# The routing stage's LayerNorm root moved from GpSimd to VectorE, and a second bank for the shared product

## The chip, the cores and the metric

The kernel runs on one core of a Trainium2 chip. A core has five engines with a queue of instructions each: TensorE (PE in the profile; PEld is its weight load), VectorE (DVE), ScalarE (ACT), GpSimd (POOL) and SyncE (SP). Each works through its queue in order and waits on semaphores for the others. The metric is the device time of one execution in microseconds (us). A measured kernel is shown by the median of its runs, and one execution of it is recorded as a profile, with the time of every instruction.

## The reference, cut to what matters

32 graphs of 256 nodes with 128 features go through four layers: a graph layer, a routed feed-forward layer, an attention layer and a layer of experts, each as `x = x + layer(layernorm(x))`. The change lies in the last one:

```python
def _layernorm(x, axis=-1, eps=1e-05):
    m = jnp.mean(x, axis=axis, keepdims=True)
    v = jnp.var(x, axis=axis, keepdims=True)
    return (x - m) / jnp.sqrt(v + eps)
...
def _L1_ffn_ref(x, Wr, W1s, b1s, W2s, b2s, W1p, b1p, W2p, b2p):
    B, S, D, F, E, K = (8, 1024, 128, 512, 8, 2)
    gelu = lambda t: jax.nn.gelu(t, approximate=False)
    shared = gelu(x @ W1s + b1s) @ W2s + b2s
    rw = jax.nn.softmax(x @ Wr, axis=-1)
    topw, topi = jax.lax.top_k(rw, K)
    ...
    priv = jnp.einsum('bsef,efd->bsed', h, W2p) + b2p
    routed = jnp.einsum('bsed,bse->bsd', priv, mask)
    return shared + routed
```

Every one of the 8192 rows is normalised, goes through the shared network, and goes to the two of eight experts with the largest logits.

## The kernel before, in words

`program` runs the stages one after another, each a block with one queue per engine and a barrier at its end: `gnn0`, `ffn0`, `gnn1`, then `route`, `experts` and `combine`. `X` holds all rows on chip throughout. `route` (from line 1022) is the stage of the change. It computes the shared network and adds it into `X`, chooses two experts for each row, and scatters the normalised rows into one region for each expert of the table `rows_in` in main memory; `experts` starts by reading that table.

`route` is a software pipeline over the 32 graphs. `sweep4` writes an engine's `body` out once for each of the first iterations, then as a loop of four iterations, then once for each of the last. In iteration i, `at(lag)` is graph i - lag, so work on eight graphs is in flight, and the order of the statements in `body` is the order of the queue. Nothing is scheduled beyond that. For each graph, an iteration holds:

- VectorE: `bn_stats` (line 1244) and `bn_aggr` (line 1287) give mean and variance in `d_mv` (lag 0); `d_xn` (line 1270) is the normalised graph (lag 4); `max`, `max_index` and so on give the two experts up to `d_hot` and `d_both` (line 1277, lag 6); from the counts `d_pc` come ranks, and `d_row` (line 1259), the row numbers for the scatter (lag 7); line 1216 adds the shared product `d_py` into `X` (lag 8); line 1282 writes a row's target into the payload `d_pay`.
- TensorE, in this order: the counts `d_pc` (lines 1359 and 1360, lag 7, which wait for `d_both`), the transpose `d_px` (lag 5), the router's logits `d_pr` (line 1371, lag 6), the shared product `d_py` (line 1378, lag 7), the hidden layer `d_ph` (line 1385, lag 6).
- ScalarE: copies of `d_px` and of `d_xn` into the payload, and the gelu into `d_hT` (line 1341), which `d_py` waits for.
- GpSimd: for lag 7 a small step `d_waited` (line 1169, which waits for payload and row numbers) and four indirect scatters (line 1173). The payload has four buffers, so a scatter may be up to about three graphs late before others wait for it.

The root of the variance is taken for four graphs at once, 8 columns, in `d_rstd`. In every fourth iteration GpSimd, after its four scatters, adds the epsilon (line 1179, `d_ve`) and raises the result to the power -0.5 (line 1182); in the next iteration `d_xn` of the first of those graphs waits for it (semaphore `scale`). After the first root GpSimd also makes the constants of `late_constants`, the largest a memset of `d_padding` (line 1157).

The product `d_py` has one bank, so in each iteration TensorE's `d_py` waits until the add of the graph before into `X` has read it (semaphore `added`); that add itself waits for the logits of its iteration.

Of the kernel before, what the change touches and what calls it, by code (L numbers as in the profile page):

```python
# [84 lines left out]
def phase(g):  # L85
    return g[2]
# [935 lines left out]
def route(nc, outer, X, ident, mhalf, lneps, weights, slot_e, slot_row, rows_in, route_weights, weights_in, expert_weights, expert_weights_in, d):  # L1022


    with ExitStack() as ctx:
# [24 lines left out]
        ve = sb("d_ve", [P, GRAPHS // 2, 2, TILES])  # L1050
# [31 lines left out]
        p_y = bank("d_py")  # L1082
# [7 lines left out]
        scale = sem("d_scale")  # L1090
        normed = sem("d_normed")
# [24 lines left out]
        with nc.Block() as block:  # L1116
# [18 lines left out]
            def _(pool):  # L1135
# [26 lines left out]
                def body(at):  # L1162
                    if g := at(7):
                        pool.wait_ge(payload, count(g, 2))
                        pool.wait_ge(packed, count(g, 2))
                        pool.wait_ge(placed, count(g, 8))

                        pool.wait_ge(relay, count(g, 1, back=2))
                        pool.tensor_tensor(waited[par(g)][:, :], ident[:, 0:1], ident[:, 0:1], ALU.mult).then_inc(relay, 1)
                        for t in range(TILES):  # L1170
                            for k in range(CHOICES):
                                n = t * CHOICES + k
                                pool.indirect_dma_start(  # L1173
                                    out=rows_in, out_offset=bass.IndirectOffsetOnAxis(ap=row[phase(g)][:, n:n + 1], axis=0),
                                    in_=pay[k][phase(g)][:, t, :], in_offset=None).then_inc(scattered[phase(g)], 16)
                    if (g := at(0)) and phase(g) == 3:
                        four = bass.ds(2 * fours(g), 2)
                        pool.wait_ge(stats, count(g, 4))
                        pool.tensor_tensor(ve[:, four, :, :].rearrange("p a b t -> p (a b t)"),
                                           mv[:, :, :, :].rearrange("p q t s -> p (q t) s")[:, :, 1], lneps[:, :], ALU.add).then_inc(scale, 1)  # L1180
                        pool.wait_ge(scale, 2 * fours(g) + 1)
                        pool.tensor_tensor(rstd[:, four, :, :].rearrange("p a b t -> p (a b t)"), ve[:, four, :, :].rearrange("p a b t -> p (a b t)"),
                                           mhalf[:, :], ALU.pow).then_inc(scale, 1)
                        if isinstance(fours(g), int) and fours(g) == 0:
                            late_constants()
# [6 lines left out]
            def _(dve):  # L1192
                dve.wait_ge(weights_in, 16 * 5)
                b2e = expert_weights[3]

                def body(at):
# [9 lines left out]
                    if g := g4:  # L1206
                        dve.wait_ge(counted, count(g, 1))
                        dve.tensor_tensor(carry1[par(g)][:, :], carry[par(g)][:, :], p_c[:, 64:64 + EXPERTS], ALU.add).then_inc(placed, 1)
                        dve.tensor_tensor(rank[par(g)][:, :, :].rearrange("p t e -> p (t e)"), p_c[:, 0:TILES * EXPERTS],
                                               start8[:, :, :].rearrange("p t e -> p (t e)"), ALU.add).then_inc(placed, 1)  # L1210
                    if g := at(8):
                        x = graph_rows(X, g)
                        dve.wait_ge(product, count(g, 1))
                        if g3:
                            dve.wait_ge(logits, count(g3, 1))
                        dve.tensor_tensor(x, x, p_y[:, 0:NODES], ALU.add).then_inc(added, 1)
                    elif g3:
                        dve.wait_ge(logits, count(g3, 1))
                    if g := g3:
                        for t in range(TILES):  # L1220
                            dve.max(best[par(g)][:, t, :], p_r[:, t * EXPERTS:(t + 1) * EXPERTS]).then_inc(picked, 1)
                    if g := g4:
                        a, b = par(g), 1 - par(g)
                        dve.wait_ge(placed, count(g, 8, 2))
                        dve.tensor_tensor(carry[b][:, :], carry1[a][:, :], p_c[:, 64 + EXPERTS:64 + 2 * EXPERTS], ALU.add).then_inc(placed, 1)
                        dve.tensor_tensor(rank[a][:, 0, :], rank[a][:, 0, :], carry[a][:, :], ALU.add).then_inc(placed, 1)
                        dve.tensor_tensor(rank[a][:, 1, :], rank[a][:, 1, :], carry1[a][:, :], ALU.add).then_inc(placed, 1)
                    if g := g3:
                        dve.wait_ge(picked, count(g, 8, 2))
                        dve.tensor_tensor(gap[par(g)][:, :], best[par(g)][:, :, 0], best[par(g)][:, :, 1], ALU.subtract).then_inc(picked, 1)  # L1230
                        for t in range(TILES):
                            dve.max_index(besti[par(g)][:, t, :], best[par(g)][:, t, :], p_r[:, t * EXPERTS:(t + 1) * EXPERTS]).then_inc(picked, 1)
                    if g := g4:
                        a = par(g)
                        dve.wait_ge(placed, count(g, 8, 5))
                        dve.tensor_tensor(chosen[a][:, :, :, :], hot[a][:, :, :, :],
                                               rank[a][:, :, :].unsqueeze(2).to_broadcast([P, TILES, CHOICES, EXPERTS]), ALU.mult).then_inc(placed, 1)
                    if g := g3:
                        dve.wait_ge(picked, count(g, 8, 5))
                        dve.tensor_copy(bestf[par(g)][:, :, :], besti[par(g)][:, :, 0:CHOICES]).then_inc(picked, 1)  # L1240
                    if g := g0:
                        x = graph_rows(X, g)
                        for t in range(TILES):
                            dve.bn_stats(st[par(g)][:, t, :], x[:, t * D:(t + 1) * D]).then_inc(stats, 1)
                    if g := g4:
                        a = par(g)
                        dve.wait_ge(placed, count(g, 8, 6))
                        dve.tensor_reduce(rowf[a][:, :], chosen[a][:, :, :, :].rearrange("p t k e -> p (t k) e"), AX.X, ALU.add).then_inc(placed, 1)
                    if g := g3:
# [5 lines left out]
                                               ALU.is_equal).then_inc(picked, 1)  # L1255
                    if g := g4:
# [5 lines left out]
                        for k, sign in ((0, 0.5), (1, -0.5)):  # L1262
                            dve.tensor_scalar(one_of(weights, g, slice(k * TILES, k * TILES + TILES)), th[a][:, :], sign, 0.5, ALU.mult, ALU.add).then_inc(weighed, 1)
                    if g := at(4):
                        x = graph_rows(X, g)
                        dve.wait_ge(scale, 2 * fours(g) + 2)
# [83 lines left out]
            def _(pe):  # L1350
# [3 lines left out]
                def body(at):  # L1354
# [18 lines left out]
                    if g := at(7):  # L1373
                        pe.wait_ge(gelu, count(g, 4))
                        pe.wait_ge(added, count(g, 1, back=1))
                        for t in range(TILES):
                            for f in range(4):
                                mm = nc.tensor.matmul(p_y[:, t * D:(t + 1) * D], hT[par(g)][:, f, t * P:(t + 1) * P], W2[:, f, :],
# [405 lines left out]
```

## Time and profile before

| | us |
|---|---|
| Median of 3 runs (1666.51 to 1670.59) | 1666.63 |
| The profiled execution | 1667.06 |
| its span, first to last instruction | 1665.40 |
| TensorE busy in the span | 1374.2 (83%) |
| VectorE busy | 1120.6 (67%) |
| ScalarE busy | 971.5 (58%) |
| GpSimd busy | 560.3 (34%) |

The span is what the trace covers; 1.66 us of the profiled execution lie around it. Busy shares are means over stages with different limits, so they say nothing about one stage. The views used below are the groups of instructions by line (busy time, mean duration of one, and idle time of the engine just before them), the table of waits, the timeline of one engine or all (start and duration in us from the span's start, and in square brackets how long the engine had been idle and what released it), and a table of stretches with busy times and the clock granted to TensorE (1.00 is 2.4 GHz, 0.50 is 1.2 GHz; a value between is a mean over the stretch).

### The profile page before, as it was taken

Reading aid. Unit: us, or ns where it says so; the run is one execution under the profiler, and the core shown is the slowest. Engines: PE = TensorE matmul, PEld = TensorE weight load, DVE = VectorE, ACT = ScalarE, POOL = GpSimd, SP = SyncE. Lnnn points to the kernel's source line nnn. Section 1 sums busy time; section 2 is a strip of 40 time slices with the busy share of each in tenths; the row PEclk is TensorE's granted clock in tenths of the full one; section 3 lists DMA queues with packets and bytes.
Section 4 is the critical chain, followed back from the end, with each engine's and each line's share of the span. In section 5 each row is a group of like instructions: output and inputs, shape, how many; then the busy total and the mean of one; then the engine's idle time right before and its main releaser. Section 6 shows DMA issues by size and latency. Waiting matters only on the chain. (4 is left out here: it accounts for less than half of the span.)

```text
span 1665.4 us, 40034 instructions
## 1 busy us (share of the span) xinstructions
PE 1374.2 (83%) x9480; PEld 1186.3 (71%) x9481; DVE 1120.6 (67%) x4532; ACT 971.5 (58%) x2389; POOL 560.3 (34%) x877
## 2 busy tenths in 40 slices
PE   2999979998478888888888888878888499999950
PEld 1777779998257766767676777767777489999950
DVE  3999856665478888888888888866655444444425
ACT  1666646664277777777777777744444244444433
POOL 3887621111211111111111100017767545555540
PEclk9999989999589999999999999979998899999985
DMA  7322110000100000000000000033111322222239
GB/s 215 101 89 88 63 30 1 0 0 1 43 15 15 15 15 16 14 15 14 15 14 15 14 15 15 2 127 70 44 41 40 67 64 70 71 70 71 70 85 252
DMA packets 94616, 82.57 MB, mean 50 GB/s; under 512 B 11062, under 2 KB 79030, under 8 KB 94390
## 3 DMA queue, kind: packets, MB, share of 16 engines
q1 hardware_dynamic: 75302, 57.71, 12.4%
q0 software_dynamic: 8704, 17.91, 3.4%
q10 hardware_dynamic: 10512, 5.90, 1.4%
q8 instruction: 30, 0.49, 0.1%
q14 instruction: 68, 0.56, 0.1%
HBM read 56.50 MB, written 24.20 MB: 48 GB/s over the span
## 5 line engine op out<-in xcount | busy, mean ns | idle before, releaser
L880 PE MATMUL c_po<-c_V,c_ET 128*128 128x129 f32 x2048 | 279.9, 280 | 86.0 <-DVE c_z L685 83.6
L880 PEld LDWEIGHTS c_po<-c_V,c_ET 128*128 128x128 f32 x2048 | 249.4, 191 | 109.2 <-DVE c_z L685 67.7
L787 ACT ACTIVATE c_E<-c_L,c_shift 128x256 f32<-128x256 f32 x512 | 234.1, 511 | 1.4 <-DVE c_shift L740 1.4
L774 ACT COPY c_ET<-c_pe 128x512 f32<-128x512 f32 x256 | 149.3, 584 | 145.0 <-PE c_pe L103 143.7
L1514 ACT ACTIVATE e_hT<-e_ph,e_b 128x256 f32<-128x256 f32 x288 | 120.8, 471 | 170.1 <-PE e_ph L1544 168.6
L652 DVE CUSTOM_DVE_ANT_0 c_L<-c_pk,c_mask 128x256 f32<-128x256 f32 x512 | 208.5, 410 | 13.7 <-PE c_pk L838 13.7
L659 DVE SCALAR_TENSOR_TENSOR c_L<-c_L 128x512 f32<-128x512 f32 x256 | 175.3, 685 | 7.7 <-PE c_pk L838 3.3
L749 POOL TENSOR_TENSOR c_ve<-c_mv,lneps 128x2 f32<-128x2 f32 x32 | 16.3, 510 | 475.7 <-DVE c_mv L731 475.7
L1496 POOL DMA_INDIRECT rows_out<-e_y,e_to x144 | 140.4, 975 | 57.2 <-issue 57.2
L685 DVE SCALAR_TENSOR_TENSOR c_z<-c_po,c_inv,c_z 128x128 f32<-128x128 f32 x448 | 155.3, 347 | 2.2
L103 PEld LDWEIGHTS c_pe<-ident,c_E 128*128 128x128 f32 x1024 | 123.7, 142 | 45.8 <-issue 41.0
L103 PE MATMUL c_pe<-ident,c_E 128*128 128x128 f32 x1024 | 153.7, 273 | 0.0
L1536 PE MATMUL e_py<-e_W,e_hT 128*128 x1152 | 140.6, 275 | 0.5 <-issue 0.4
L1173 POOL DMA_INDIRECT rows_in<-d_pay,d_row x128 | 126.3, 987 | 38.6 <-issue 32.5
L1544 PE MATMUL e_ph<-e_xT,e_W_here 128*128 128x256 f32 x576 | 138.4, 384 | 0.0
L1536 PEld LDWEIGHTS e_py<-e_W,e_hT 128*128 128x128 f32 x1152 | 134.5, 192 | 1.0 <-issue 0.9
L848 PE MATMUL c_pv<-c_values_w,c_fT 128*128 128x512 f32 x256 | 134.1, 606 | 0.4 <-ACT c_V L780 0.4
L500 PEld LDWEIGHTS b_py<-b_hT,b_W_here 128*128 128x128 f32 x1024 | 120.6, 194 | 3.6 <-issue 2.0
L500 PE MATMUL b_py<-b_hT,b_W_here 128*128 128x128 f32 x1024 | 121.0, 277 | 1.4 <-issue 1.4
L838 PE MATMUL c_pk<-c_head_keys,c_queriesT 128*128 128x256 bf16 x512 | 100.6, 280 | 24.3 <-DMA c_queriesT<-c_qkT 16.5
L469 ACT ACTIVATE b_hT<-b_py,biases 128x128 f32<-128x128 f32 x256 | 80.2, 364 | 61.0 <-PE b_py L500 48.6
L1544 PEld LDWEIGHTS e_ph<-e_xT,e_W_here 128*128 128x128 f32 x576 | 105.5, 193 | 11.6
(220 smaller groups left out, 2626.0 us busy)
## 6 DMA issues: line engine op xcount, KB each, us to landing
e_xg<-rows_in SPq DMA_DIRECT2D x72, 129.0 KB
a_AT<-in_adjT SPq DMA_DIRECT2D x32, 256.0 KB, 2.7
WC<-in_WrT SPq DMA_DIRECT2D x32, 256.0 KB, 2.8
c_AN<-in_adj SPq DMA_DIRECT2D x32, 256.0 KB, 2.7
f_y<-rows_out SPq DMA_DIRECT2D x16, 512.0 KB, 6.1
X<-in_x SPq DMA_DIRECT2D x8, 512.0 KB, 7.3
c_head_keys<-c_qkT SPq DMA_DIRECT2D x256, 1.5 KB
out<-X ACTq DMA_DIRECT2D x8, 512.0 KB, 4.4
```

The source lines that it names most:

```text
L103: return nc.tensor.transpose(out, in_, ident)
L500: mm = nc.tensor.matmul(p_y[l][:, (2 * k + t) * P:(2 * k + t + 1) * P], W_here[l][par(g)][:, t, m * HID + k * P:m * HID + (k + 1) * P], hT ...
L652: dve.tensor_tensor_reduce(L[par(g)][:, t, h, :], p_k[h % 2][:, t * NODES:(t + 1) * NODES], mask[par(g)][:, t, :], 1.0, -3.4e38, ALU.add, ...
L659: dve.scalar_tensor_tensor(out=e, in0=e, scalar=LEAK, in1=e, op0=ALU.mult, op1=ALU.max).then_inc(leaky, 1)
L685: dve.scalar_tensor_tensor(out=z[par(g)][:, t * D:(t + 1) * D], in0=p_o[i % 2][:, c:c + D], scalar=inv[par(g)][:, n:n + 1], in1=base, op0= ...
L774: act.copy(ET[w % 2][:, :], p_e[w % 2][:, :]).then_inc(e_sb, 1)
L787: act.activation(E[par(g)][:, t, h, :], L[par(g)][:, t, h, :], ACT.Exp, bias=shift[par(g)][:, n:n + 1]).then_inc(exped, 1)
L848: nc.tensor.matmul(p_v[:, :], fT[phase(g)][:, (u // 2) * P:(u // 2 + 1) * P], values_w[:, (u % 2) * 512:(u % 2 + 1) * 512], start=True, st ...
L880: mm = nc.tensor.matmul(p_o[i % 2][:, c:c + D + 1], ET[w % 2][:, (2 * k + m) * P:(2 * k + m + 1) * P], V[par(g)][:, m, n % HEADS, :], star ...
L1496: pool.indirect_dma_start(out=rows_out, out_offset=bass.IndirectOffsetOnAxis(ap=to2[par(s)][:, t:t + 1], axis=0), in_=y[par(s)][:, t, :], ...
L1536: mm = nc.tensor.matmul(p_y[par(s)][:, t * D:(t + 1) * D], hT[par(s)][:, f, t * P:(t + 1) * P], one(W2[:, bass.ds(e, 1), f * D:(f + 1) * D ...
L1544: mm = nc.tensor.matmul(p_h[par(s)][f // 2][:, (f % 2) * NODES:(f % 2 + 1) * NODES], W1_here[par(s)][:, f * P:(f + 1) * P], xT[par(s)][:, ...
```

## The change

GpSimd no longer computes the root. Its addition and power are gone, and `late_constants` follows in its queue without a wait. VectorE computes the root of the same eight columns with 13 instructions (`root(g, k)`, k from 0 to 12): the sum with epsilon, a first guess by a shift and a subtraction on the bits, a factor, and three Newton steps of three instructions. They are spread over the body between its other statements; each waits on `scale` for the one before. They run in the iteration in which `d_xn` of the first of the four graphs stands, one after the iteration of the fourth graph's statistics, so one iteration in four has them.

`d_py` has two banks, used in turn, and TensorE's product waits for the add of two graphs before instead of one.

```diff
-        ve = sb("d_ve", [P, GRAPHS // 2, 2, TILES])
+        ve = sb("d_ve", [P, 4 * TILES])
...
-        p_y = bank("d_py")
+        p_y = [bank("d_py0"), bank("d_py1")]
...
+        ROOT = 4 + 3 * 3
...
-                    if (g := at(0)) and phase(g) == 3:
-                        four = bass.ds(2 * fours(g), 2)
-                        pool.wait_ge(stats, count(g, 4))
-                        pool.tensor_tensor(ve[:, four, :, :].rearrange("p a b t -> p (a b t)"),
-                                           mv[:, :, :, :].rearrange("p q t s -> p (q t) s")[:, :, 1], lneps[:, :], ALU.add).then_inc(scale, 1)
-                        pool.wait_ge(scale, 2 * fours(g) + 1)
-                        pool.tensor_tensor(rstd[:, four, :, :].rearrange("p a b t -> p (a b t)"), ve[:, four, :, :].rearrange("p a b t -> p (a b t)"),
-                                           mhalf[:, :], ALU.pow).then_inc(scale, 1)
-                        if isinstance(fours(g), int) and fours(g) == 0:
-                            late_constants()
+                    if (g := at(3)) and isinstance(fours(g), int) and number(g) == 0:
+                        late_constants()
...
+                def root(g, k):
+
+                    if not g or phase(g) != 3:
+                        return
+                    last = k == ROOT - 1
+                    out = rstd[:, bass.ds(2 * fours(g), 2), :, :].rearrange("p a b t -> p (a b t)") if last else guess[:, :]
+                    if k:
+                        dve.wait_ge(scale, ROOT * fours(g) + k)
+                    else:
+                        dve.wait_ge(stats, count(g, 4))
+                    if k == 0:
+                        ins = dve.tensor_scalar(ve[:, :], mv[:, :, :, :].rearrange("p q t s -> p (q t) s")[:, :, 1], LN_EPS, None, ALU.add)
+                    elif k == 1:
+                        ins = dve.tensor_scalar(halved[:, :], ve[:, :].bitcast(I32), 1, None, ALU.logical_shift_right)
+                    elif k == 2:
+                        ins = dve.tensor_scalar(guess[:, :].bitcast(I32), halved[:, :], -1.0, float(0x5F3759DF), ALU.mult, ALU.add)
+                    elif k == 3:
+                        ins = dve.tensor_scalar(minus_half[:, :], ve[:, :], -0.5, None, ALU.mult)
+                    elif k % 3 == 1:
+                        ins = dve.tensor_tensor(square[:, :], guess[:, :], guess[:, :], ALU.mult)
+                    elif k % 3 == 2:
+                        ins = dve.tensor_tensor(square[:, :], square[:, :], minus_half[:, :], ALU.mult)
+                    else:
+                        ins = dve.scalar_tensor_tensor(out=out, in0=square[:, :], scalar=1.5, in1=guess[:, :], op0=ALU.add, op1=ALU.mult)
+                    ins.then_inc(scale, 1)
...
+                    root(at(1), 0)
+                    root(at(1), 1)
                     if g := at(8):
                         x = graph_rows(X, g)
                         dve.wait_ge(product, count(g, 1))
                         if g3:
                             dve.wait_ge(logits, count(g3, 1))
-                        dve.tensor_tensor(x, x, p_y[:, 0:NODES], ALU.add).then_inc(added, 1)
+                        dve.tensor_tensor(x, x, p_y[par(g)][:, 0:NODES], ALU.add).then_inc(added, 1)
                     elif g3:
                         dve.wait_ge(logits, count(g3, 1))
+                    root(at(1), 2)
...
+                    root(at(1), 11)
+                    root(at(1), 12)
                     if g := at(4):
                         x = graph_rows(X, g)
-                        dve.wait_ge(scale, 2 * fours(g) + 2)
+                        dve.wait_ge(scale, ROOT * fours(g) + ROOT)
...
-                        pe.wait_ge(added, count(g, 1, back=1))
+                        pe.wait_ge(added, count(g, 1, back=2))
                         for t in range(TILES):
                             for f in range(4):
-                                mm = nc.tensor.matmul(p_y[:, t * D:(t + 1) * D], hT[par(g)][:, f, t * P:(t + 1) * P], W2[:, f, :],
+                                mm = nc.tensor.matmul(p_y[par(g)][:, t * D:(t + 1) * D], hT[par(g)][:, f, t * P:(t + 1) * P], W2[:, f, :],
                                                       start=(f == 0), stop=(f == 3))
```

GpSimd's queue at the end of the loop of four iterations, before (`d_pay` and `d_row` are payload and row numbers; ISA and REGISTER_ALU rows only set registers or wait):

```order
L1173 DMA rows_in<-d_pay00,d_row0 69632x129
L1173 DMA rows_in<-d_pay10,d_row0 69632x129
L1179 ISA [waits d_stats]
L1179 TENSOR_TENSOR d_ve<-d_mv,lneps 128x8
L1182 REGISTER_ALU [waits d_scale]
L1182 TENSOR_TENSOR d_rstd<-d_ve,mhalf 128x8
L78 REGISTER_ALU
```

After, at the same place and on into the next graph:

```order
L1178 DMA rows_in<-d_pay00,d_row0 69632x129
L1178 DMA rows_in<-d_pay10,d_row0 69632x129
L78 REGISTER_ALU
L78 COMPARE_AND_BRANCH
L1174 TENSOR_TENSOR d_waited1<-ident 128x1 [waits d_placed,d_relay,d_packed,d_payload]
```

The wait for the statistics and the two instructions behind the scatters are gone from it; the loop goes on with the next graph's step.

VectorE's queue in the iteration that has the root, from the ranks to the choice of experts, before:

```order
L1208 TENSOR_TENSOR d_carry11<-d_carry1,d_pc 128x8 [waits d_counted]
L1209 TENSOR_TENSOR d_rank1<-d_pc,d_start8 128x16
L1213 REGISTER_ALU
L1215 ISA [waits d_product]
L1216 ISA [waits d_logits]
L1216 TENSOR_TENSOR X<-X,d_py 128x256
L1221 MAX d_best0<-d_pr 128x8 x2
```

After, at the same place:

```order
L1231 TENSOR_TENSOR d_carry11<-d_carry1,d_pc 128x8 [waits d_counted]
L1232 TENSOR_TENSOR d_rank1<-d_pc,d_start8 128x16
L1202 ISA
L1204 TENSOR_SCALAR d_ve<-d_mv 128x8 [waits d_stats]
L1200 ISA
L1206 TENSOR_SCALAR d_halved<-d_ve 128x8 [waits d_scale]
L1238 REGISTER_ALU
L1240 ISA [waits d_product]
L1241 ISA [waits d_logits]
L1241 TENSOR_TENSOR X<-X,d_py0 128x256
L1200 REGISTER_ALU
L1208 TENSOR_SCALAR d_guess<-d_halved 128x8 [waits d_scale]
```

Two steps of the root stand ahead of the add into `X`, the third behind it, each with a wait of its own.

VectorE's queue in the same iteration, at `d_xn`, before:

```order
L1263 TENSOR_SCALAR weights<-d_th1 128x2
L1266 ISA
L1267 ISA [waits d_scale]
L1268 ISA [waits d_x_turned]
L1270 ISA [waits d_payload]
L1270 TENSOR_SCALAR d_xn0<-X,d_mv,d_rstd 128x128
```

After, at the same place:

```order
L1297 TENSOR_SCALAR weights<-d_th1 128x2
L1200 REGISTER_ALU
L1214 TENSOR_TENSOR d_square<-d_square,d_minus_half 128x8 [waits d_scale]
L1200 REGISTER_ALU
L1216 ISA [waits d_scale]
L1216 SCALAR_TENSOR_TENSOR d_rstd<-d_square,d_guess 128x8
L1302 REGISTER_ALU
L1303 ISA [waits d_scale]
L1304 ISA [waits d_x_turned]
L1306 ISA [waits d_payload]
L1306 TENSOR_SCALAR d_xn0<-X,d_mv,d_rstd 128x128
```

The last two steps of the root stand directly ahead of `d_xn`, and what `d_xn` waits for is now VectorE's own.

## Rows read from the trace of the kernel before

**Rows 1.** Groups by line, 1085:1335: line, count, busy us, mean ns, idle before, releasers.

```profile
L1173 POOL DMA_INDIRECT rows_in<-d_pay,d_row x128 | 126.3, 987 | 38.6 <-issue 32.5 <-DVE d_pay L1282 4.9 <-DVE d_row L1259 0.6
L1378 PE MATMUL d_py<-d_W,d_hT 128*128 128x128 f32 x512 | 72.7, 301 | 23.2 <-DVE X L1216 23.2
...
L1182 POOL TENSOR_TENSOR d_rstd<-d_ve,mhalf 128x8 f32 (+1 forms) x8 | 13.4, 1672 | 1.1 <-POOL d_ve L1179 0.9
```

**Rows 2.** Waits, 1085:1335: waiter, waited for, us in total, times, longest.

```profile
POOL d_waited L1169 <- DVE d_row L1259: 19.1, 10, 10.0
...
DVE d_xn L1270 <- POOL d_rstd L1182: 17.9, 8, 2.6
```

**Rows 3.** Timeline of GpSimd through the routing stage.

```profile
1124.77 0.20 POOL L1169 TENSOR_TENSOR d_waited<-ident 128x1 f32<-128x1 f32 x1 [10.00 <-DVE d_row L1259]
...
1148.20 0.21 POOL L1169 TENSOR_TENSOR d_waited<-ident 128x1 f32<-128x1 f32 x1
...
1153.37 0.22 POOL L1179 TENSOR_TENSOR d_ve<-d_mv,lneps 128x8 f32<-128x8 f32 x1
...
1155.33 0.18 POOL L1169 TENSOR_TENSOR d_waited<-ident 128x1 f32<-128x1 f32 x1
...
1281.42 2.33 POOL L1173 DMA_INDIRECT rows_in<-d_pay,d_row  x1 [0.30 <-issue]
...
1300.77 0.97 POOL L1173 DMA_INDIRECT rows_in<-d_pay,d_row  x1 [2.03 <-issue]
...
1318.84 1.06 POOL L1173 DMA_INDIRECT rows_in<-d_pay,d_row  x1 [0.30 <-issue]
```

**Rows 4.** Timeline of all engines, one plain graph from counts to counts.

```profile
1216.67 1.70 ACT L1341 ACTIVATE d_hT<-d_ph,d_b 128x256 f32<-128x256 f32 x4 [2.83 <-PE d_ph L1385]
...
1217.34 0.29 PE L1359 MATMUL d_pc<-d_both,d_upper 128*128 128x16 f32 x2
...
1218.61 0.42 DVE L1216 TENSOR_TENSOR X<-X,d_py 128x256 f32 x1 [0.47 <-PE d_pr L1371]
...
1219.16 0.16 DVE L1226 TENSOR_TENSOR d_rank<-d_rank,d_carry 128x8 f32<-128x8 f32 x1
1219.17 2.02 PE L1378 MATMUL d_py<-d_W,d_hT 128*128 128x128 f32 x16 [0.71 <-DVE X L1216]
1219.24 0.16 DVE L1227 TENSOR_TENSOR d_rank<-d_rank,d_carry 128x8 f32<-128x8 f32 x1
...
1221.65 0.17 DVE L1277 TENSOR_TENSOR d_both<-d_hot 128x16 f32<-128x16 f32 x1
...
1222.76 0.29 PE L1359 MATMUL d_pc<-d_both,d_upper 128*128 128x16 f32 x2
```

**Rows 5.** Timeline of all engines in an iteration that waits for the root.

```profile
1228.88 0.60 DVE L1270 TENSOR_SCALAR d_xn<-X,d_mv,d_rstd 128x128 f32 x2 [2.45 <-POOL d_rstd L1182]
...
1229.39 0.17 DVE L1277 TENSOR_TENSOR d_both<-d_hot 128x16 f32<-128x16 f32 x1
...
1229.69 0.39 PE L1359 MATMUL d_pc<-d_both,d_upper 128*128 128x16 f32 x2 [1.34 <-DVE d_both L1277]
```

**Rows 6.** Timeline: the first `d_xn` beside the memset, and seven immediate dependents.

```profile
1110.66 3.69 DVE L1270 TENSOR_SCALAR d_xn<-X,d_mv,d_rstd 128x128 f32<-128x128 f32 x2 [1.69 <-POOL d_rstd L1182]
1110.70 3.51 POOL L1157 MEMSET d_padding<- 128x4096 f32 x1
...
1315.14 1.24 DVE L1309 TENSOR_TENSOR d_end<-d_end,d_taken_slots 1x1 f32<-1x1 f32 x7
```

**Rows 7.** Timeline of TensorE, then its stretch (mean granted clock third from the end).

```profile
1254.70 0.39 PE L1359 MATMUL d_pc<-d_both,d_upper 128*128 128x16 f32 x2 [1.34 <-DVE d_both L1277]
...
1256.65 3.75 PE L1378 MATMUL d_py<-d_W,d_hT 128*128 128x128 f32 x16 [0.71 <-DVE X L1216]
...
1250.00:1260.00 10.00, 7.95 (x49) 7.33 (x48) 6.55 (x48) 2.75 (x8) 8.24 (x11) 0.79 0.12 40
```

**Rows 8.** Timeline: the first read of the experts' stage.

```profile
1328.96 0.42 SPq L1453 DMA_DIRECT2D e_xg<-rows_in  x1
```

More of the change, by code:

```diff
@@ L1049, in route @@
         mv = sb("d_mv", [P, 4, TILES, 2])
-        ve = sb("d_ve", [P, GRAPHS // 2, 2, TILES])
+        ve = sb("d_ve", [P, 4 * TILES])
+        halved = sb("d_halved", [P, 4 * TILES], I32)
+        minus_half = sb("d_minus_half", [P, 4 * TILES])
+        guess = sb("d_guess", [P, 4 * TILES])
+        square = sb("d_square", [P, 4 * TILES])
         rstd = sb("d_rstd", [P, GRAPHS // 2, 2, TILES])
@@ L1221, in body @@
                             dve.max(best[par(g)][:, t, :], p_r[:, t * EXPERTS:(t + 1) * EXPERTS]).then_inc(picked, 1)
+                    root(at(1), 3)
                     if g := g4:
@@ L1227, in body @@
                         dve.tensor_tensor(rank[a][:, 1, :], rank[a][:, 1, :], carry1[a][:, :], ALU.add).then_inc(placed, 1)
+                    root(at(1), 4)
                     if g := g3:
@@ L1232, in body @@
                             dve.max_index(besti[par(g)][:, t, :], best[par(g)][:, t, :], p_r[:, t * EXPERTS:(t + 1) * EXPERTS]).then_inc(picked, 1)
+                    root(at(1), 5)
                     if g := g4:
@@ L1237, in body @@
                                                rank[a][:, :, :].unsqueeze(2).to_broadcast([P, TILES, CHOICES, EXPERTS]), ALU.mult).then_inc(placed, 1)
+                    root(at(1), 6)
                     if g := g3:
@@ L1240, in body @@
                         dve.tensor_copy(bestf[par(g)][:, :, :], besti[par(g)][:, :, 0:CHOICES]).then_inc(picked, 1)
+                    root(at(1), 7)
                     if g := g0:
@@ L1244, in body @@
                             dve.bn_stats(st[par(g)][:, t, :], x[:, t * D:(t + 1) * D]).then_inc(stats, 1)
+                    root(at(1), 8)
                     if g := g4:
@@ L1248, in body @@
                         dve.tensor_reduce(rowf[a][:, :], chosen[a][:, :, :, :].rearrange("p t k e -> p (t k) e"), AX.X, ALU.add).then_inc(placed, 1)
+                    root(at(1), 9)
                     if g := g3:
@@ L1255, in body @@
                                                ALU.is_equal).then_inc(picked, 1)
+                    root(at(1), 10)
                     if g := g4:
```

## The prediction

> **What bounds the kernel now.** The change lies in the routing stage alone, so I looked for the stretch from its first work to the first read of the next stage, and then asked, in this order, which engine has the most work in it, who waits for whom, and what one graph costs each engine. The groups by line put GpSimd ahead: 128 scatters of 987 ns, with idle time before them that is mostly their own issue, and eight rounds of the inverse root; TensorE's shared product has 23.2 us of idle time before it, all of it released by VectorE's add into `X` [rows 1]. The waits show that VectorE loses 17.9 us in eight pieces to GpSimd's root, and that GpSimd waits for VectorE's row numbers 19.1 us, of which the first 10.0 is only the start of the stage [rows 2].
>
> GpSimd's own order of time decides it. From its first step at 1124.77 to the end of its last scatter (1318.84 + 1.06 = 1319.90) are 195.1 us. When it waits for nothing, one graph takes 1148.20 to 1153.37 = 5.17 us, and the addition and the power after every fourth graph take 1153.37 to 1155.33 = 1.96 us [rows 3]. So 32 x 5.17 = 165.4, seven rounds of the power after the first scatters 13.7, waits for rows 19.1 - 10.0 = 9.1, and two delays without a cause in the trace (one scatter of 2.33 where the mean is 0.99, one pause of 2.03 where 0.30 is usual: 3.1 more than usual) [rows 1, 3] make 191.3; 3.8 stay unexplained. **GpSimd's queue is what the stage lasts.** The next stage's first read stands 9.06 us behind its end [rows 8].
>
> Now one plain graph on the other two engines [rows 4]. TensorE goes from 1217.34 to 1222.76, 5.42 us, and 0.71 of that is the wait for the add into `X`; without it 4.71. VectorE's circle is: counts to the add into `X` 1217.34 to 1218.61 = 1.27, add to `d_both` 1218.61 to 1221.65 = 3.04, `d_both` to the next counts 1229.39 to 1229.69 = 0.30 [rows 4, 5]: 4.61 us. Every fourth graph VectorE stands 2.45 us before `d_xn`, because the root stands in GpSimd's queue behind four scatters, and TensorE then stands 1.34 us for `d_both` [rows 5].
>
> **The change, part by part.**
>
> *The power leaves GpSimd.* It takes 1.96 us out of a queue that is never long idle, seven times between the first and last scatter: 13.7 us. It also unties the loop: a late GpSimd no longer delays the root, so the 2.45 us of VectorE go, and a late scatter is felt only when the payload buffers, four graphs deep, run out.
>
> *The root on VectorE.* Thirteen instructions of 128x8 in one graph of four, each waiting for the one before. Two stand ahead of the add into `X`, where VectorE has 0.47 us to wait anyway [rows 4]: nothing. Eleven stand in the chain from that add to `d_both`. No instruction of the trace is a row of this root, so bounds: neighbours without a dependence start 0.08 us apart (1219.16, 1219.24) [rows 4], 11 x 0.08 = 0.9; immediate dependents 1.24 / 7 = 0.18 apart [rows 6], 11 x 0.18 = 1.9. Since nearly all have other work between them but also a register computed for their wait, I take 0.12: 1.3 us. The fourth graph's circle is then 4.61 + 1.3 = 5.9, and four graphs 3 x 4.71 + 5.9 = 20.0 us, against 4 x 5.17 = 20.7 of GpSimd. **GpSimd stays the bound, with scatters only**, and the loop runs just ahead of it. Less than nothing is excluded for these instructions: they are pure additions to VectorE.
>
> The Trainium skill, VectorE: DVE Perf Modes, section The DRAIN you can't avoid, speaks against many small instructions: it has the next one start only when the pipe is empty. The row differs: two instructions of 0.16 start 0.08 apart [rows 4]. By the page the eleven would cost 11 x 0.16 = 1.8 us, the four graphs 20.5, and the forecast would move by under 2 us.
>
> *The second bank of `d_py`.* The 0.71 us before the product go in 31 graphs; next late is the gelu, which ends at 1216.67 + 1.70 = 1218.37, 0.8 before the product starts today [rows 4], so nearly all is gained. While GpSimd sets the pace this alone is worth nothing; it is what makes 4.71 possible, and without it the loop (5.42 a graph) would be slower than the scatters (5.17).
>
> *The late constants.* The memset of the padding moves ahead of the first root, since nothing on GpSimd waits there now. Today it runs at 1110.70 for 3.51 and the first pair of `d_xn` stands in it for 3.69 [rows 6]. Bounds: the first `d_xn` comes up to 2.6 us earlier (1.96 of power and 3.51 of memset gone, 13 x 0.18 = 2.3 of root and 0.6 of its own come), or up to 0.3 later if the root's first steps are held by the memset. I take 0.5 us of gain, near the second end, because the only row of this kind shows VectorE held.
>
> *The sum.* After: 165.4 + 3.1 + W, where W is what remains of the 9.1 + 3.8 = 12.9 of waits and their longer issue. Part of them came from a slow TensorE clock: a product took 3.75 us instead of 2.02 in 1250 to 1260, where the mean granted clock is 0.79 of 2.4 GHz, so partly at 1.2 [rows 4, 7]. With the loop only 0.7 us in four graphs ahead, neither end is safe; I take half, 6.4. That gives 174.9 against 195.1: 20.2, with the constants 20.7. The stretch behind the last scatter is left at 9.06. The profiled execution took 1667.06 us (span 1665.40), so 1646.4; the median of the runs lies 0.4 below that execution: **1646.0 us**.
>
> **The rivals.**
>
> *VectorE becomes the bound.* Four of the root's steps are tensor_scalar, the kind of `d_xn`, which stood through the memset [rows 6]. If each is held by up to one scatter (0.99) [rows 1], the root costs at most 1.3 + 4.0 = 5.3 us; with half of that holding it costs 3.3, the fourth graph 7.9 and four graphs 22.0, 1.3 more than GpSimd needs, 10.4 over the 32 graphs. With 3.2, half of the forecast's W, beside it: 165.4 + 3.1 + 10.4 + 3.2 = 182.1, with the constants a gain of 13.5, less the 0.4: 1653 us. For it: the row of the memset. Against it: scatters keep a mean of 987 ns next to VectorE's work, with its casts and copies among it. The Trainium skill, SBUF — State Buffer, section Who interferes with whom, names the same class (copy, cast and tensor_scalar may take the port pair that GpSimd needs, and the second to issue blocks for the whole instruction). By that rule the scatters could be the ones held: 4 x 0.16 x 8 = 5.1 us on GpSimd, 1651 us, inside this rival.
>
> *GpSimd never waits.* W = 0: 1639.5 us, and less if the padding writes, which start with VectorE's end, are further ahead of the last scatter. For it: the loop is faster on paper in every group of four. Against it: at the start of the loop GpSimd catches up before any lead exists.
>
> *Nothing to measure.* The change doesn't do what it says: the fourth graph's rows arrive later by what the power took, so GpSimd idles where it computed. It needs four graphs of 20.7 + 1.96 = 22.7 us, so a root of 22.7 - 14.1 - 4.6 = 4.0 us in the chain, and all waits to stay as they are: only the constants and the two ends are left, about 1664 us. Against it: eleven immediate dependents cost 1.9.
>
> *Slower: TensorE at 1.2 GHz.* The fourth graph still gives TensorE a pause of 5.9 - 4.71 = 1.2 us, about today's 1.34, and the slow product of today comes 2 us after such a pause [rows 7]. A graph at the low clock costs 4.71 x 3.75 / 2.02 = 8.7, 3.5 more than a scatter period. To lose the 20.7 us and 5 more takes 26 / 3.5, so from 8 of the 32 graphs at the low clock on it is slower; at ten graphs it is 1646 + 35 less the 6.4 that W already holds, about 1675 us. Against it: the waits of 0.71 in all other graphs, which today precede and follow the pause, are gone.
>
> **How the numbers follow.** Forecast (1646.0) 0.66; VectorE the bound (1653) 0.18; no wait (1639.5) 0.09; nothing to measure (1664) 0.03; slower (1675) 0.04. The range reaches from W = 0 with 2.5 us for the constants, 1637, to the VectorE rival with its root at 3.6 us, 1656. A measurement of this kernel can tell about 0.3%, 5 us, from no change: faster by more 0.93, within 0.03, slower by more 0.04.
>
> **What would show it.** Right: GpSimd's steps follow each other at 5.2 us from the second graph on, with few waits for `d_row`; no wait of `d_xn` for GpSimd; the product starts within 0.1 us of the router's logits; the last scatter ends near 1299; VectorE's root costs 1.0 to 1.9 us in one graph of four. Wrong: GpSimd waits for `d_row` in every fourth graph (then VectorE bounds), scatters longer than 1.0 us (then the port does), or the granted clock below full in more than a tenth of the stage. If the last scatter ends early and the first read of the experts doesn't follow, the end of the stage was not GpSimd's.

## The result, and the profile after

The changed kernel takes **1638.43 us** (median of six, 1637.20 to 1643.66), the kernel before, beside it, 1667.01 (six, 1664.27 to 1670.59): a ratio of 0.9833, with a 95% interval from 0.9816 to 0.985. That is 28.6 us less, where 21 were forecast. The profiled execution of the changed kernel took 1643.66, the slowest of its six; a second one, profiled beside the experiments, took 1640.47.

First, groups of instructions by line of the changed kernel, 1085:1312 (busy us, mean ns, idle time before and what ended it), which answer to [rows 1] and [rows 2]:

```profile
L1178 POOL DMA_INDIRECT rows_in<-d_pay,d_row x128 | 125.0, 977 | 35.4 <-issue 29.1 <-DVE d_row L1293 2.6 <-DVE d_pay L1318 2.1
L1414 PE MATMUL d_py<-d_W,d_hT 128*128 128x128 f32 x512 | 67.9, 288 | 0.7 <-ACT d_hT L1377 0.6
L1306 DVE TENSOR_SCALAR d_xn<-X,d_mv,d_rstd 128x128 f32 x40 | 12.5, 359 | 4.9 <-issue 2.7 <-DVE d_rstd L1216 2.1
L1174 POOL TENSOR_TENSOR d_waited<-ident 128x1 f32<-128x1 f32 x32 | 8.9, 277 | 16.8 <-DVE d_row L1293 16.1
```

The product no longer waits for the add into `X` (23.2 us before, 0.7 of another cause now). `d_xn` waits for no other engine (17.9 us before). The scatters are as long as they were, 977 ns against 987.

The timeline of GpSimd in the changed kernel, which answers to [rows 3], and the padding writes and first read of the next stage, which answer to [rows 8]:

```profile
1127.13 0.20 POOL L1174 TENSOR_TENSOR d_waited<-ident 128x1 f32<-128x1 f32 x1 [13.41 <-DVE d_row L1293]
...
1261.00 2.22 POOL L1174 TENSOR_TENSOR d_waited<-ident 128x1 f32<-128x1 f32 x1
...
1298.81 0.95 POOL L1178 DMA_INDIRECT rows_in<-d_pay,d_row  x1 [0.30 <-issue]
```

```profile
1289.55 4.36 SPq L1117 DMA_DIRECT2D rows_in<-d_padding  x4
...
1305.68 38.26 SPq L1489 DMA_DIRECT2D e_xg<-rows_in  x13
```

From the first step to the end of the last scatter are 172.6 us (1127.13 to 1299.76), before 195.1. Of 16.1 us of waits for `d_row` 13.4 are the start of the stage, so 2.7 are left of 9.1. The next stage's first read follows 5.92 us behind the last scatter, before 9.06.

TensorE in the changed kernel, three plain graphs and a fourth one, which answers to [rows 4] and [rows 5]:

```profile
1140.20 0.29 PE L1395 MATMUL d_pc<-d_both,d_upper 128*128 128x16 f32 x2
...
1141.29 2.05 PE L1414 MATMUL d_py<-d_W,d_hT 128*128 128x128 f32 x16
...
1144.91 0.29 PE L1395 MATMUL d_pc<-d_both,d_upper 128*128 128x16 f32 x2
...
1149.62 0.29 PE L1395 MATMUL d_pc<-d_both,d_upper 128*128 128x16 f32 x2
...
1156.36 0.39 PE L1395 MATMUL d_pc<-d_both,d_upper 128*128 128x16 f32 x2 [1.87 <-DVE d_both L1313]
```

A plain graph is 1140.20 to 1144.91 = 4.71 us, as forecast. The fourth is 1149.62 to 1156.36 = 6.74, not 5.9: the root costs its chain 2.0 us. VectorE's timeline at the end of that graph shows where some of it goes: the last root step and the `d_xn` behind it each wait for the instruction just before.

```profile
1154.26 0.17 DVE L1214 TENSOR_TENSOR d_square<-d_square,d_minus_half 128x8 f32<-128x8 f32 x1
1154.94 0.17 DVE L1216 SCALAR_TENSOR_TENSOR d_rstd<-d_square,d_guess 128x8 f32 x1 [0.51 <-DVE d_square L1214]
1155.54 0.61 DVE L1306 TENSOR_SCALAR d_xn<-X,d_mv,d_rstd 128x128 f32 x2 [0.43 <-DVE d_rstd L1216]
```

So four graphs of the loop take 20.8 us undisturbed and four of GpSimd 20.7: the two are level. The stage as a whole, from GpSimd's first instruction to the next stage's first read, lasts 197.3 us, before 223.1; 2.5 of the 25.8 are missing between the profiled executions because the stage began that much later in this one.

### The profile page after: what moved, and what is told of

It is laid out like the page before. It is cut to its first block and busy times, and to the rows that moved or that the text cites. A ratio compares the mean times of both kernels' runs of the same rounds, so it can differ in the third digit from the quotient of the medians.

```text
span 1642.1 us, 40177 instructions
## 1 busy us (share of the span) xinstructions
PE 1367.9 (83%) x9480; PEld 1176.8 (72%) x9481; DVE 1129.8 (69%) x4636; ACT 972.8 (59%) x2389; POOL 545.7 (33%) x861
## 3 DMA queue, kind: packets, MB, share of 16 engines
q1 hardware_dynamic: 75302, 57.71, 12.7%
## 5 line engine op out<-in xcount | busy, mean ns | idle before, releaser
L652 DVE CUSTOM_DVE_ANT_0 c_L<-c_pk,c_mask 128x256 f32<-128x256 f32 x512 | 208.1, 409 | 13.7 <-PE c_pk L838 13.7
```

Source lines behind the costliest of these rows:

```text
L652: dve.tensor_tensor_reduce(L[par(g)][:, t, h, :], p_k[h % 2][:, t * NODES:(t + 1) * NODES], mask[par(g)][:, t, :], 1.0, -3.4e38, ALU.add, ...
```

## The experiments

They ran on three chips, four kernels on each, always with the kernel before beside them (medians 1671.51, 1669.08 and 1666.82; its own executions spread from 1663 to 1677, more than those of any other version). "Stretch" is GpSimd's first step to the end of its last scatter; "the loop" is four graphs in a steady part of it.

**The two halves apart.** `one_bank` keeps the root on VectorE and gives back the bank; `bank_only` is the kernel before with the second bank.

```diff
-        p_y = [bank("d_py0"), bank("d_py1")]
+        p_y = [bank("d_py0")] * 2
...
-                        pe.wait_ge(added, count(g, 1, back=2))
+                        pe.wait_ge(added, count(g, 1, back=1))
```

> The changed kernel with one bank for the shared product again (PE's product waits for the add into X of the graph just before). Before 1667.0 us, changed 1638.4 us. Theory (GpSimd's scatter queue, 20.7 us per four graphs, and the loop, now 20.9, are almost level): a plain graph goes back from 4.71 to 5.42 us and the fourth stays near 6.7, so four graphs take 3 x 5.42 + 6.7 = 23.0 us and the loop bounds: 8 x 2.1 = 17 us more than the changed kernel, about 1655 us, GpSimd waiting for d_row some 17 us. Rival (GpSimd alone bounds, the bank is worth nothing): 1638 to 1640 us. Rival (all of the gain came from the bank): 1667 us or more, since the root's instructions come on top.

> The kernel before with the second bank alone; the power and its add stay in GpSimd's queue. The step of the prediction (GpSimd bounds with the power in it, the bank is worth nothing alone): 1664 to 1667 us, GpSimd's waits for d_row still near 9 us. Rival (the row waits come from the 5.42 us graph and go with it): GpSimd then takes 4 x 5.17 + 1.96 = 22.6 us per four graphs without waiting, 9 us less in all: 1657 to 1659 us. Rival (the bank is what gained): 1645 us or less.

Measured: `one_bank` 1662.05 us, 0.9941 [0.9918, 0.9964]; `bank_only` 1659.68, 0.9932 [0.9903, 0.9961]. About 10 and 11 us by their ratios (6 to 14 and 6 to 16 by their intervals), 21 together, where the whole change gives 28 to 31. The stretch shows the excess more plainly: it goes from 195.1 to 186.9, to 186.7, and with both to 172.6, which is 8.2 and 8.4 us singly, 22.5 together. Groups by line of `one_bank`:

```profile
L1414 PE MATMUL d_py<-d_W,d_hT 128*128 128x128 f32 x512 | 69.2, 292 | 23.8 <-DVE X L1241 23.6 <-ACT d_hT L1377 0.2
...
L1174 POOL TENSOR_TENSOR d_waited<-ident 128x1 f32<-128x1 f32 x32 | 6.3, 196 | 26.4 <-DVE d_row L1293 26.0
```

GpSimd has no power left and idles instead: 26.0 us for rows, 12.7 of them at the start. The loop (23.1) bounds. The waits of `bank_only`, for the other half:

```profile
DVE d_xn L1270 <- POOL d_rstd L1182: 24.3, 8, 4.0
PE d_pc L1359 <- DVE d_both L1277: 19.5, 7, 3.1
POOL d_waited L1169 <- DVE d_row L1259: 13.3, 7, 9.0
```

The row waits fall from 9.1 to 4.3 (13.3 less the 9.0 at the start), and VectorE's waits for the root rise from 17.9 to 24.3. The loop is fast enough now, and GpSimd's queue with the power in it bounds: 165.4 of scatters, 13.7 of power and the 4.3 make 183.4 of the 186.7 us. Through the root the loop hangs on that queue: TensorE stands 2.88 to 3.07 us in every fourth graph, its granted clock falls to 1.2 GHz behind five of six such pauses, and GpSimd's row waits stand behind these falls. Each half alone runs into the bound that the other takes away. The step "the bank is worth nothing alone" falls.

**GpSimd's queue made longer.** A second small step for each graph, behind the first.

```diff
+                        pool.wait_ge(relay, count(g, 2, 1))
+                        pool.tensor_tensor(waited[par(g)][:, :], waited[par(g)][:, :], ident[:, 0:1], ALU.mult).then_inc(relay, 1)
```

> The changed kernel with GpSimd's small step d_waited done twice for each graph, the second waiting for the first: 0.21 us and an issue gap of about 0.2 us more per graph in GpSimd's queue, nothing more on any other engine. Theory (GpSimd's queue is at its limit): 32 x 0.4 = 13 us, less some 1.6 us for the loop's 20.9 against 20.7: 1648 to 1652 us. Rival (the loop bounds and GpSimd follows with time in hand): 1638 to 1640 us.

Measured: 1645.89 us, 0.9841 [0.9812, 0.987]. GpSimd's timeline in this kernel:

```profile
1170.38 0.21 POOL L1174 TENSOR_TENSOR d_waited<-ident 128x1 f32<-128x1 f32 x1
1170.67 0.20 POOL L1176 TENSOR_TENSOR d_waited<-d_waited,ident 128x1 f32<-128x1 f32 x1
...
1175.83 0.31 POOL L1174 TENSOR_TENSOR d_waited<-ident 128x1 f32<-128x1 f32 x1
```

The step adds 0.29 us to a graph, not the 0.4 expected: 1170.38 to 1175.83 are 5.45, where the change has 5.16. The stretch is 177.0, some 4 to 5 more than the changed kernel's two profiles show (172.6, 171.8), of 32 x 0.29 = 9. The median stands 6 to 7.5 above the changed kernel's two, on another chip; by the ratios it is 1 to 4, which their intervals don't separate. So the reading rests on the profile: from the third graph on no step of GpSimd waits for rows any more, and the stretch is longer by about half of what the steps add. It lies between both theories: GpSimd's queue does set the end, and a loop that is nearly as long had been costing the changed kernel a part of it already.

**The root made shorter and longer.** Two Newton steps instead of three (twice, on two chips), and five.

```diff
-        ROOT = 4 + 3 * 3
+        ROOT = 4 + 3 * 2
```

> The changed kernel with two Newton steps in place of three, so three dependent instructions fewer in the fourth graph's chain ahead of d_xn (the root is then less exact, by some millionths). Theory (GpSimd 20.7 us per four graphs, loop 20.9, almost level): the loop falls to about 20.3 us, GpSimd bounds, and at most 8 x 0.2 = 1.6 us is gained: 1636 to 1638 us. Rival (the loop with VectorE's chain bounds): 8 x 0.6 = 5 us gained, 1633 us.

> The changed kernel with two Newton steps once more, beside the runs that follow (0.978 of the kernel before when it ran first). If GpSimd's 20.65 us per four graphs bound it, with the loop at 20.3: 0.978 again, 1632 to 1637 us. If the first was chance: 0.982, like the changed kernel.

> The changed kernel with five Newton steps, six more dependent instructions at the end of the chain, right ahead of d_xn. If the loop with VectorE's chain bounds as soon as it is longer than GpSimd's 20.7 us: the fourth graph takes 6 x 0.2 = 1.2 us more, four graphs 22.0, and the time is some 8 x 1.2 = 9 us above the changed kernel's, 0.987 to 0.988 of the kernel before. Rival (GpSimd bounds and the loop has time in hand): 0.982 to 0.983, no change.

Measured: two steps 1634.08 us, 0.9779 [0.9749, 0.9809], and 1635.55, 0.9806 [0.9779, 0.9833]; five steps 1654.05, 0.9914 [0.9887, 0.9941]. Between the payload writes of one graph and the next on VectorE, the fourth graph takes 6.13 us with two steps instead of 6.66, and the loop 20.26; five steps make the fourth graph 7.88. That is 0.53 / 3 = 0.18 and 1.22 / 6 = 0.20 us for each step of the chain. But five steps cost 14 to 16 us, not 9, for one more reason, which its TensorE waits and its stretches show (mean granted clock third from the end):

```profile
1203.09 0.39 PE L1401 MATMUL d_pc<-d_both,d_upper 128*128 128x16 f32 x2 [2.95 <-DVE d_both L1319]
```

```profile
1200.00:1204.00 4.00, 1.05 (x10) 0.92 (x9) 2.87 (x19) 1.09 (x4) 3.07 (x4) 1.00 0.15 50
1204.00:1208.00 4.00, 4.00 (x21) 3.89 (x21) 3.27 (x26) 0.98 (x3) 1.77 (x3) 0.59 0.10 33
1208.00:1212.00 4.00, 4.00 (x30) 3.72 (x29) 1.66 (x18) 2.64 (x8) 3.09 (x4) 0.98 0.15 50
```

TensorE stands 2.95 us for `d_both`, and right behind that runs at 1.2 of 2.4 GHz: the next graph takes 6.51 us instead of 4.88. It does so after all five fourth graphs of the steady part, so four graphs take 23.66, not 22.0. The stretches of the same size of two Newton steps (`two_again`) hold no fall:

```profile
1208.00:1212.00 4.00, 3.55 (x24) 2.99 (x23) 3.48 (x29) 2.01 (x7) 3.21 (x5) 1.00 0.16 54
1212.00:1216.00 4.00, 3.33 (x28) 3.31 (x29) 3.17 (x27) 1.50 (x6) 3.20 (x5) 1.00 0.15 50
```

There the wait is at most 1.3 us, and between 1122 and 1278 the granted clock is full in both profiles. In the changed kernel the wait is 1.7 to 1.9, and each of its two profiles holds one fall in that part; the kernel before, with 1.34 and the 0.71 of every other graph around it, has four. So the length of the pause goes along with the falls but doesn't settle them alone: `two_fill` has pauses of 1.4 to 1.6 and no fall, `two_act_zero` (both below) one behind 1.46.

**The same root in other places.** Thirteen instructions as before, the later ones one or two slots ahead.

```diff
                         for t in range(TILES):
                             dve.max_index(besti[par(g)][:, t, :], best[par(g)][:, t, :], p_r[:, t * EXPERTS:(t + 1) * EXPERTS]).then_inc(picked, 1)
+                            if t == 0:
+                                root(at(1), 6)
...
+                    root(at(1), 12)
                     if g := g4:
                         a = par(g)
                         dve.wait_ge(placed, count(g, 8, 7))
...
-                    root(at(1), 11)
-                    root(at(1), 12)
```

> The changed kernel once more, beside the runs that follow. All theories: 0.983 of the kernel before, as it measured first, 1637 to 1640 us.

> The changed kernel with the same thirteen root instructions in other places: from the fifth Newton instruction on each stands one or two slots further ahead, so that the last is done before d_row and d_xn no longer follows right behind it. Theory one (the fourth graph's 2.0 us above a plain one are mostly two waits of about 0.5 and 0.4 us for the instruction just before, not the instructions themselves): the fourth graph falls from 6.7 to about 5.8 us and the loop to 20.0; GpSimd's 20.7 bounds, and 1 to 2 us are gained over the changed kernel, as with two Newton steps, with no exactness lost. Theory two (each instruction costs its place wherever it stands): the fourth graph stays at 6.5 us or more and the time is that of the changed kernel within 1 us.

Measured: the changed kernel 1640.10 us, 0.9817 [0.9788, 0.9845]; `early_root` 1640.24, 0.9817 [0.9789, 0.9846]. The fourth graph falls only to about 6.4 us and the loop to 20.63. VectorE's timeline in it:

```profile
1212.74 0.17 DVE L1214 TENSOR_TENSOR d_square<-d_square,d_minus_half 128x8 f32<-128x8 f32 x1
1212.95 0.20 DVE L1291 TENSOR_TENSOR d_hot<-d_iota,d_bestf 128x32 f32<-128x32 f32 x1
1213.20 0.17 DVE L1216 SCALAR_TENSOR_TENSOR d_rstd<-d_square,d_guess 128x8 f32 x1
```

The wait ahead of the last step is gone, but the neighbours now start 0.21 and 0.25 us apart. Theory one falls: the loop gains 0.2 us of the 0.9 that the two visible waits held, and moving the steps mostly moves their cost.

**What of a step is its dependence.** Two Newton steps with three fillers of the same shape, which depend on nothing.

```diff
+                        if not isinstance(fours(g), int) or fours(g):
+                            dve.wait_ge(filled, 3 * fours(g))
+                        dve.tensor_tensor(filler[:, k, :], ident[:, 0:8], ident[:, 0:8], ALU.mult).then_inc(filled, 1)
```

> Two Newton steps, and three VectorE instructions of the same size (128x8) in the places where the third Newton step stood, which read a constant and depend on nothing, so that only the dependence differs from the changed kernel. Theory one (an instruction of the root costs 0.19 us in the fourth graph because it waits for the one before): the fillers cost 0.08 to 0.12 us each, the fourth graph is 6.35 to 6.5 us, four graphs 20.5, GpSimd bounds with 20.65, and the time stays that of two Newton steps. Theory two (the instruction costs that by itself, with its semaphore): 20.83 us per four graphs, and the time is that of the changed kernel, 4 to 5 us more.

Measured: 1637.89 us, 0.9815 [0.9788, 0.9842], 2.3 above `two_again` on the same chip. The loop takes 20.69, 0.43 more than with two steps. What the fillers themselves add shows between `d_rowf` and `d_xn` of a fourth graph, where they stand: with two steps, with two and fillers, and with three (`after_again`):

```profile
1210.46 0.17 DVE L1280 TENSOR_REDUCE d_rowf<-d_chosen 128x4 f32<-128x32 f32 x1
...
1211.82 0.70 DVE L1303 TENSOR_SCALAR d_xn<-X,d_mv,d_rstd 128x128 f32 x2 [0.32 <-issue]
```

```profile
1211.52 0.18 DVE L1288 TENSOR_REDUCE d_rowf<-d_chosen 128x4 f32<-128x32 f32 x1
...
1213.20 0.60 DVE L1314 TENSOR_SCALAR d_xn<-X,d_mv,d_rstd 128x128 f32 x2 [0.37 <-issue]
```

```profile
1213.34 0.18 DVE L1280 TENSOR_REDUCE d_rowf<-d_chosen 128x4 f32<-128x32 f32 x1
...
1215.33 0.60 DVE L1306 TENSOR_SCALAR d_xn<-X,d_mv,d_rstd 128x128 f32 x2 [0.42 <-DVE d_rstd L1216]
```

These are 1.36, 1.68 and 1.99 us: three fillers add 0.32, three root steps 0.63. So about half of a step's 0.2 us is the instruction with its own wait and signal, and half is its dependence. The other 0.1 of the 0.43 isn't the fillers' own: other VectorE instructions take longer in those graphs, `d_ve` 0.41 us instead of 0.17 in one of them. Theory one has the fillers right (0.08 to 0.12 each was expected) and the loop not (20.5); the 2.3 us of the medians are not separated by the intervals, and in the two profiles the stretch is the same (168.6 and 168.9), while the first read follows the last scatter 1.8 us later.

**The start of the stage.** VectorE's first root step in the changed kernel stands in GpSimd's memset:

```profile
1111.19 2.09 DVE L1204 TENSOR_SCALAR d_ve<-d_mv 128x8 f32<-128x8 f32 x1
```

So ScalarE makes the zeros instead, in the changed kernel, with the root in its earlier places, and with two Newton steps.

```diff
-                    made(pool.memset(padding[:, :, 0:D], 0.0))
...
+                act.activation(padding[:, :, 0:D], ident[:, :].unsqueeze(1).to_broadcast([P, PAD_TILES, D]), ACT.Copy, scale=0.0).then_inc(zeroed, 1)
```

> The changed kernel with the 3.5 us memset of d_padding taken from GpSimd and made by ScalarE (a copy of ident with scale zero), which has nothing to do then. Theory (GpSimd's memset holds VectorE's first root instruction for about 2 us, and the whole stage starts that much later): the first d_ve falls from 2.09 to 0.17 us, the first transpose comes 2 us earlier, and the time is 2 us less than the changed kernel's. Rival (the hold is covered, the first scatters wait for something else): no difference.

> Both together: the root in its earlier places and the zeros made by ScalarE. Theory: the two gains lie in different parts of the stage (its start, its steady part) and add up: 3 to 4 us less than the changed kernel, 1634 to 1636 us where that takes 1638.4. Rival (GpSimd's queue takes back what the loop gains): no more than the 2 us of the start.

> Two Newton steps, and the zeros of d_padding made by ScalarE in place of GpSimd's memset: the version that is to beat both. Theory (the stage begins 1.3 to 2 us earlier and GpSimd's queue, which bounds, passes that on): 1.5 to 2 us less than with two Newton steps alone. Rival (as with the changed kernel, where the earlier start was lost again in the loop): the same time.

Measured: 1641.07 us, 0.9821 [0.9792, 0.985]; 1639.02, 0.981 [0.9782, 0.9839]; 1635.38, 0.98 [0.9773, 0.9827]. None differs from its twin without it. The hold itself is removed, as `act_zero` shows:

```profile
1111.14 0.17 DVE L1204 TENSOR_SCALAR d_ve<-d_mv 128x8 f32<-128x8 f32 x1
```

In `two_act_zero` GpSimd's first step stands 14.77 us behind the stage's first instruction, in `two_again` 16.90. The 2.1 us are given back: the stretch is 1.0 longer, since the one long scatter that every execution has took 3.07 us instead of 2.11, and the first read follows 5.65 us behind the last scatter instead of 4.66, its padding writes being only 10.1 us ahead and not 12.7. From the stage's first instruction to that read are 190.3 and 190.5 us. In `act_zero` two falls of the clock stand in the stretch, which is 3.5 us longer than that of `after_again`. Part of why `two_act_zero` gains nothing can be read: its loop takes 20.7 us, by the counts, where that of `two_again` takes 20.24, and one fall of the clock adds 1.6, so the loop's end, and with it the padding writes, comes no earlier against the last scatter. The third root step there takes 0.34 to 0.40 us in all four iterations of the loop, in `two_again` 0.16 to 0.24, and it ends with a scatter:

```profile
1187.66 0.98 POOL L1178 DMA_INDIRECT rows_in<-d_pay,d_row  x1 [0.16 <-issue]
...
1188.22 0.40 DVE L1208 TENSOR_SCALAR d_guess<-d_halved 128x8 int32<-128x8 int32 x1
```

The scatter ends at 1188.64, the step at 1188.62. That is about half of the 0.45 us; no run shows where the rest comes from.

The fastest version is the change with two Newton steps, where a root less exact will do (by some millionths, by arithmetic; no run measured it): twelve executions on two chips lie between 1632.93 and 1639.32, twelve of the change on two others between 1637.20 and 1643.66. By the medians it is 3 to 6 us faster, though the intervals of the ratios overlap and the two never ran on one chip.

## Why the forecast was near, and what it missed

The time lies inside the range, 7.6 us below the forecast, by the following steps.

- *GpSimd's queue bounds the stage.* Held: its stretch lost 22.5 us of the 23.4 between the two profiled executions, and a longer queue lengthened it. But the loop isn't 0.7 us shorter in four graphs, as the sum had it; it is 0.1 longer, so the two are level. That the root's wrong size (below) cost so little is luck: the 0.7 us of margin took it up almost exactly. So is the last scatter's end, 1299.76 where 1299 was forecast: that stage began 2.5 us later and its stretch was 2.3 shorter.
- *The power, 13.7 us, leaves and unties the loop.* Held: no wait of `d_xn` for GpSimd. What the tie is worth without the work no run separates: from `bank_only` to the change both go, and the stretch loses 14.1 us.
- *The root costs 1.3 us (bounds 0.9 to 1.9).* Too small, and the end of the bounds too: 2.0. The upper bound took the spacing of immediate dependents, 0.18 [rows 6], for eleven steps. The steps measured 0.18 to 0.20, and `two_fill` shows that even without the dependence one costs 0.1 between other work. The Trainium skill, VectorE: DVE Perf Modes, section The DRAIN you can't avoid, has the next instruction start only when the pipe is empty, and earlier where it is not held. The prediction used the first half; the 1.8 us that it estimated from it came nearer than my 1.3, and the rows of neighbours without a wait, 0.08 apart, agree with the second.
- *The second bank: 0.71 us in 31 graphs, a plain graph of 4.71, worth nothing alone.* The size is exact; "nothing alone" was wrong, by 8 us of stretch. I had counted the row waits as GpSimd's own. 7.3 of the 9.1 us are three waits of 2.91, 1.58 and 2.84, each behind a fall of TensorE's clock in the loop.
- *W, half of 12.9.* With the two delays I had 9.5 above the bare 165.4; the two profiles show 7.2 and 6.4. The row waits fell to 2.7. The falls of the clock were the rest of W: four in the profile of before, which made four graphs last 24.2 to 26.3 us instead of 23.4, and one in each of the change.
- *The tail, left at 9.06.* This was the term not worked out: 5.92 and 6.34. The rival "GpSimd never waits" named a mechanism that goes along with it, padding writes further ahead of the last scatter, though no run moves these writes alone. They are 4.9 us ahead and the read 9.1 behind in the kernel before, 4.9 and 9.3 in `one_bank`, 7.6 and 7.3 with five steps, 10.2 and 5.9 in the change, 12.7 and 4.7 in `two_again`.
- *The constants, 0.5.* 0.2 in the first profile, 1.7 in the second. TensorE was granted 1.2 GHz for the first 20 us of the stage in the kernel before and in the first profile of the change, and for the first 14 in the second. So the 0.2 compares like with like, and the 1.7 has the clock in it. The memset did hold the root's first step.

So of the 7.6 us some 3 are the tail and 2 to 3 are W; the rest is the start and the difference between executions. Of the rivals, *VectorE becomes the bound* was the nearest to its mechanism, but for another cause in the main. The scatters aren't held (977 ns). The root's steps are, but only now and then and for some 0.2 us each: the second one takes 0.35 to 0.36 in three iterations of the change's second profile, each time ending with a scatter. Most of the chain's length is its own instructions. *TensorE at 1.2 GHz* came once in each profile of the change, with waits of 1.7 to 1.9 us, where the rival needed eight graphs; five Newton steps brought it behind every fourth graph of the steady part.

## What to carry to other kernels

Where two engines wait for each other through a shared queue, price both halves of a change together: here either half gave 8 us of the stage and both gave 22.5. Count small dependent instructions at what a chain of them shows, about 0.2 us each here, even with other work in between, and cut their number before moving them. Work out what follows the bound's end too: where the producer finished earlier, the tail was 3 us shorter.

## What was not expected of the hardware

- Five Newton steps lengthened TensorE's pause from 1.9 to 2.95 us, and the granted clock then fell to 1.2 GHz behind each of five; the fall cost 1.6 us a time, more than the six instructions.
- Every profile has one GpSimd instruction, at or just behind its 98th to 103rd scatter, that takes 1.9 to 3.1 us instead of 0.2 or 1.0 (a scatter of 2.33 in [rows 3], the step at 1261.00 above). No run tells why.
- ScalarE wrote the 128x4096 zeros in 3.62 us and VectorE's `d_ve` beside it took 0.17; GpSimd's memset of 3.50 us held it for 2.09. The Trainium skill, SBUF — State Buffer, section Who interferes with whom, lets tensor_scalar take a port pair that GpSimd shares, and the second to issue waits for the whole instruction; the memset's row agrees. Beside the scatters, which stayed at 977 ns, it is VectorE that waits, and only at their end: in the change's two profiles its casts, copies and tensor_scalar steps of up to eight columns took 0.22 us or more in 49 of the 83 cases in which they ended with a scatter, and in 12 of 353 others.
